# Second attention and the qkv projection in one block, and semaphores cleared by ranges

### What does this kernel compute?

```python
x = x + _layernorm(_L0_attn_ref(_layernorm(x), Wqg, Wkv, Wo, ls_iaw, ls_hws))
x = x + _layernorm(_L0_ffn_ref(_layernorm(x), gate_up_packed, gate_up_scales, down_packed, down_scales))
x = x + _layernorm(_L1_attn_ref(_layernorm(x), Wq, Wk, Wv, Wo))
x = x + _layernorm(_L1_ffn_ref(_layernorm(x), gate_w, up_w, down_w, gate_s, up_s, down_s))

def _L1_attn_ref(x, Wq, Wk, Wv, Wo):          # H, G = 32, 8; GS = 4; HD = 16
    q = (x @ Wq.T).reshape(b, s, G, GS, HD)
    k = (x @ Wk.T).reshape(b, s, G, HD)
    v = (x @ Wv.T).reshape(b, s, G, HD)
    scores = jnp.einsum('bqgjd,bkgd->bgjqk', q, k) / np.sqrt(HD).astype(np.float32)
    scores = jnp.where(mask, -jnp.inf, scores)
    w = jax.nn.softmax(scores, axis=-1)
    ctx = jnp.einsum('bgjqk,bkgd->bqgjd', w, v).reshape(b, s, D)
    return ctx @ Wo.T
```

### What was edited?

The second attention is no stage of its own: its instruction streams follow the down projection in the block of layer0, in the same PSUM banks and in SBUF regions that the earlier steps have left. The qkv projection of tiles 0 to 4 moves into the last steps of the down projection; tiles 5 to 7 are projected between the first fills and the first four chunks of pass1. The projected tiles 0 to 3 are kept in the upper slots of qkv (place). GpSimd writes the padding and builds the first group in two halves, the second one after the last projection. ScalarE waits for the stores of the last new tokens before it writes the first transposed operands, which lie in that memory. The qkv weights' raw words are loaded elsewhere, once the gate and up products are done. Each stage's end clears runs of neighbouring semaphore numbers by one instruction each.

```diff
+def place(t):
+
+    return (t + NT // 2) % NT
...
     def __exit__(self, *e):
         if e[0] is None:
-            for s in self.sems:
-                self.nc.sync.sem_clear(s)
+            numbers = sorted(s.num for s in self.sems)
+            for i, n in enumerate(numbers):
+                if i == 0 or numbers[i - 1] != n - 1:
+                    first = n
+                if i + 1 == len(numbers) or numbers[i + 1] != n + 1:
+                    self.nc.sync.sem_clear(range(first, n + 1))
             self.nc.all_engine_barrier()
...
-    def __init__(self, st, w_mem, raw_mem, K, src, ps, qkv, x_ready):
+    def __init__(self, st, w_mem, raw_free, K, src, ps, qkv, x_ready):
         w = [w_mem.sb(f"wqkv{i}", [P, KD, C1], F32R) for i in range(2)]
-        self.weights = SplitWeights(st, w, src.rearrange("(k p) c -> p k c", p=P), KD, C1, bufs=2, mem=raw_mem)
+        self.weights = SplitWeights(st, w, src.rearrange("(k p) c -> p k c", p=P), KD, C1, bufs=2, mem=w_mem)
+        self.raw_free = raw_free
         self.w, self.xT, self.ps, self.qkv, self.x_ready = w, K["xT"], ps, qkv, x_ready
         self.s_mm, self.s_q, self.s_kv = st.sem("mm"), st.sem("q"), st.sem("kv")
 
...
+        act.activation(self.qkv[:, place(t), 0:D], self.ps[t % 2][0][:], ACT.Copy).then_inc(self.s_q, 1)
...
+        dve.tensor_copy(self.qkv[:, place(t), D:C1], self.ps[t % 2][1][:, 0:C1 - D]).then_inc(self.s_kv, 1)
...
     def sync(self, sp, t):
+        if t == 0:
+            self.raw_free(sp)
         if 0 <= t < KD:
             self.weights.load_one(sp, t)
 
+    AT = {5: (0, 1), 6: (2,), 7: (3,), NT: (4,)}
+
     def tensor(self, pe, t):
...
+        for i in self.AT.get(t, ()):
+            self.project(pe, i)
...
     def scalar(self, act, t):
         if 1 <= t <= KD:
             self.weights.split_hi_one(act, t - 1)
...
+        for i in self.AT.get(t, ()):
+            self.read_q(act, i)
 
     def vector(self, dve, t):
         if 1 <= t <= KD:
             self.weights.split_lo_one(dve, t - 1)
...
+        for i in self.AT.get(t, ()):
+            if i < 4:
                 self.read_kv(dve, i)
...
-def layer1_heads(nc, st, K):
+def layer1_heads(nc, st, mem, late, K, qkv_proj, down, fill_ps, p1_ps, p2_ps, sum_ps):
...
+    ex = [[mem.sb(f"ex{c}{j}", [P, 512]) for j in range(GS1)] for c in range(RING)]
+    qa = [mem.sb(f"qa{e}", [P, NT, PAIR, P], F32R) for e in range(2)]
+    ka = [mem.sb(f"ka{e}", [P, NT, P], F32R) for e in range(2)]
+    va = [mem.sb(f"va{e}", [P, NT, 32]) for e in range(2)]
     qt = [[late.sb(f"qt{e}{p}", [P, N], F32R) for p in range(PAIR)] for e in range(TRIPLE)]
     kt = [late.sb(f"kt{e}", [P, N], F32R) for e in range(TRIPLE)]
...
+    mx = [mem.sb(f"mx{p}", [P, 2, NT, 2]) for p in range(PAIR)]
+    mm_ = mem.sb("m", [P, 2, NT])
+    sums = mem.sb("sums", [P, N])
+    causal = mem.sb("causal", [P, 512])
+    rden = mem.sb("rden", [P, HALF, GS1])
+    assert mem.at <= OTHER - NT * C1 and late.at <= 2 * HALF * 2 * N
...
+        if g < 0:
+            out += [(4, "k", 0, 0, 1), (4, "q", 0, 0, 1)]
...
-    FIRST = [(0, "k", 0, 0, 0), (0, "k", 0, 0, 1), (0, "q", 0, 0, 0), (0, "q", 0, 0, 1)]
+    FIRST = [(0, "k", 0, 0, 0), (0, "q", 0, 0, 0)]
+    EARLY = 4
     TAIL = [(0, "o", G1 - 1, 0, 0), (0, "o", G1 - 1, 0, 1)]
...
+            _, kind, g, p, h = x
+            if kind == "k":
+                pe.wait_ge(s_ka, g + 2 if g else h + 1)
+            if kind == "q":
+                pe.wait_ge(s_qa, g + 2 if g else h + 1)
...
+            if c == 0:
+                pe.wait_ge(*FREED["q", g, p, 0 if g == 0 and p == 0 else 1])
+            if c == EARLY and g == 0 and p == 0:
+                pe.wait_ge(*FREED["q", 0, 0, 1])
...
+                if g + 1 < G1 and (g >= 0 or n >= EARLY):
+                    pass1(g + 1, n // NP1, n % NP1)
...
+        qkv_proj.project(pe, 5)
+        for x in FIRST:
+            fill(x)
+        pe.wait_ge(down.s_xt_lo, NT)
+        pass1(0, 0, 0)
+        pass1(0, 0, 1)
+        qkv_proj.project(pe, 6)
+        pass1(0, 0, 2)
+        pass1(0, 0, 3)
+        qkv_proj.project(pe, 7)
+        for g in range(-1, G1):
+            turn(g)
...
+        qkv_proj.read_q(act, 5)
+        for p in range(2):
+            act.wait_ge(down.s_store[p], 16 * (NT // 2))
+        for x in FIRST:
+            read_fill(x)
+        qkv_proj.read_q(act, 6)
+        qkv_proj.read_q(act, 7)
+        for g in range(-1, G1):
+            turn(g)
...
+        def pads():
+            pool.wait_ge(down.s_lhs_lo, 2 * NT)
             for e in range(2):
                 spare = ka[e][:].rearrange("p t (h r) -> p t h r", h=2)
...
+                link(pool.memset(spare[:, :, :, MROW:ROWS].bitcast(F32), 0.0))
+                link(pool.memset(spare[:, :, :, MROW:MROW + 2].bitcast(F32), -1.0))
+                link(pool.memset(qa[e][:].rearrange("p t a (h r) -> p (t a h) r", h=2)[:, :, MROW:ROWS].bitcast(F32), 0.0))
+                link(pool.memset(va[e][:], 0.0))
+                link(pool.memset(va[e][:, :, HD1:HD1 + 1], 1.0))
...
+        pads()
+        for h in range(2):
+            pool.wait_ge(qkv_proj.s_q, HALF * (h + 1))
+            pool.wait_ge(qkv_proj.s_kv, HALF * (h + 1))
+            build(0, slice(HALF * (1 - h), HALF * (2 - h)))
+        for g in range(1, G1):
+            if g >= 2:
+                pool.wait_ge(s_fill, FILLED["m", g - 2, 1, 1])
+            build(g, slice(0, NT))
...
+    def vector(dve):
+        link = Chain(dve, s_dve)
+        dve.sem_inc(s_max, BANKS)
+        qkv_proj.read_kv(dve, 4)
+        for p in range(PAIR):
+            link(dve.memset(mx[p][:], -3.0e38))
+        dve.memset(causal[:, 0:512 - P], 0.0)
+        link(dve.tensor_copy(causal[:, 512 - P:512], mask_q[:]))
...
+                if g + 1 < G1 and (g >= 0 or n >= EARLY):
+                    maxima(g + 1, n // NP1, n % NP1)
+
+        qkv_proj.read_kv(dve, 5)
+        maxima(0, 0, 0)
+        maxima(0, 0, 1)
+        qkv_proj.read_kv(dve, 6)
+        maxima(0, 0, 2)
+        maxima(0, 0, 3)
+        qkv_proj.read_kv(dve, 7)
+        for g in range(-1, G1):
+            turn(g)
+        for x in TAIL:
+            output(x)
+
+    return tensor, scalar, gpsimd, vector
...
+                late_st = st.part("heads1" + tag)
...
-                qkv = QkvProjection(qkv_st, at(0, "qkv1", X), at(23552, "qkv1"), K, T["Wqkv1"], gu_ps, K["qkv"],
+                qkv = QkvProjection(qkv_st, at(0, "qkv1", X), lambda sp: sp.wait_ge(gu.s_mm, 4 * KI), K, T["Wqkv1"], gu_ps, K["qkv"],
...
+
+                late = Region(nc, X, "heads1" + tag, LATE)
+                heads1 = layer1_heads(nc, late_st, at(0, "heads1"), late, K, qkv, down, y_ps[0], [y_ps[1], *tr_ps], [*gu_ps[1], gu_ps[0][0]], gu_ps[0][1])
...
+                        heads1[0](pe)
...
+                        heads1[1](act)
...
                         down.vector(dve)
-
-            with Stage(nc, "heads1" + tag) as st:
-                K["late"] = Region(nc, X, "heads1" + tag, late.at - KD * N)
-                layer1_heads(nc, st, K)
+                        heads1[3](dve)
+
+                    @block.gpsimd
+                    def _(pool):
+                        heads1[2](pool)
```

More of the change, by code:

```diff
@@ L1526, in layer1_heads @@
     s_p2, s_exp, s_av, s_sum = st.sem("p2"), st.sem("exp"), st.sem("av"), st.sem("sum")
-    s_dve, s_pool, s_init = st.sem("dve"), st.sem("pool"), st.sem("init")
+    s_dve, s_pool = st.sem("dve"), st.sem("pool")
     P1 = []
@@ L1572, in layer1_heads @@
     FILL_ORDER = sorted(FILLED, key=FILLED.get)
[L1574 to L1581, removed]
-                if kind == "k":
[L1583 to L1628, removed]
@@ new lines, in tensor, with fill, pass1, pass2 @@
+    def tensor(pe):
+        pe.sem_inc(s_av, RING)
+        def fill(x):
+            _, kind, g, p, h = x
[3 more added lines that the diff above has]
+                pe.wait_ge(s_qa, g + 2 if g else h + 1)
+            if kind == "m":
+                pe.wait_ge(s_mq, PAIR * g + p + 1)
+            if kind == "o":
+                pe.wait_ge(s_sum, 2 * g + h + 2)
+            n = FILLED[x[1:]]
+            if n > 1:
+                pe.wait_ge(*FREED[FILL_ORDER[n - 2]])
+            for t in range(HALF):
+                tile, cols = h * HALF + t, slice(t * P, (t + 1) * P)
+                if kind == "k":
+                    tr = pe.transpose(fill_ps[:, cols].bitcast(F32R), ka[g % 2][:, place(tile), :], ident_r[:])
+                elif kind == "o":
+                    tr = pe.transpose(fill_ps[:, cols], sums[:, tile * P:(tile + 1) * P], ident[:])
+                else:
+                    tr = pe.transpose(fill_ps[:, cols].bitcast(F32R), qa[g % 2][:, place(tile), p, :], ident_r[:])
+            tr.then_inc(s_fill, 1)
+        def pass1(g, p, c):
+            i, lo, n, used = P1[c]
+            if c == 0:
[3 more added lines that the diff above has]
+            for h in range(2):
+                at = 2 * (NP1 * (PAIR * g + p) + c) + h
```

(282 more changed lines are left out.)

40 lines of the change are left out of this document (4 added, 36 removed).

### Where does the old version spend its time?

How to read it: one execution, slowest core, us unless ns; L and a number is a source line. 1 busy time by engine, 2 the same in 40 slices (tenths; PEclk the granted TensorE clock), 3 DMA queues, 4 the chain that set the end, 5 groups by cost and what they waited for, 6 DMA issues and landing times. The chain is left out here.

```text
span 3318.9 us, 51686 instructions
## 1 busy us (share of the span) xinstructions
PE 3084.9 (93%) x18400; PEld 2497.2 (75%) x18400; DVE 2134.5 (64%) x5271; ACT 1575.6 (47%) x2551; POOL 68.7 (2%) x122
## 2 busy tenths in 40 slices
PE   5999999999997999989969999999999979998898
PEld 4999999987776444468769999999878764444687
DVE  4677777776764677452647777777766646764525
ACT  3555555553232466642335555555532325666322
POOL 0000000000001011000000000000000010110000
PEclk9999999999998699889979999999999986999899
DMA  1000000012420000022200000000124200000321
GB/s 55 20 19 19 19 19 19 20 49 61 108 82 22 1 1 1 1 93 77 81 27 20 20 19 19 19 19 20 48 63 118 72 20 1 1 1 1 102 71 51
DMA packets 119019, 122.62 MB, mean 37 GB/s; under 512 B 24640, under 2 KB 82752, under 8 KB 118848
## 3 DMA queue, kind: packets, MB, share of 16 engines
q1 hardware_dynamic: 118848, 120.39, 12.2%
HBM read 103.59 MB, written 16.78 MB: 36 GB/s over the span
## 5 line engine op out<-in xcount | busy, mean ns | idle before, releaser
L677 PE MATMUL heads0b_fill<-heads0b_w,xT_hi 128*128 128x384 f32 x1024 | 265.7, 340 | 14.7 <-DVE heads0b_w L910 14.7
L677 PE MATMUL heads0a_fill<-heads0a_w,xT_hi 128*128 128x384 f32 x1024 | 266.2, 341 | 6.4 <-DVE heads0a_w L910 6.4
L716 PEld LDWEIGHTS heads0b_agg_ps<-heads0b_vn,heads0b_attn 128*128 128x128 f32 x2048 | 244.6, 192 | 15.1 <-DVE heads0b_attn L953 5.7
L716 PE MATMUL heads0b_agg_ps<-heads0b_vn,heads0b_attn 128*128 128x128 f32 x2048 | 250.9, 277 | 5.5 <-DVE heads0b_attn L953 3.4
L716 PEld LDWEIGHTS heads0a_agg_ps<-heads0a_vn,heads0a_attn 128*128 128x128 f32 x2048 | 244.1, 192 | 15.0 <-DVE heads0a_attn L953 5.4
L716 PE MATMUL heads0a_agg_ps<-heads0a_vn,heads0a_attn 128*128 128x128 f32 x2048 | 250.3, 277 | 5.2 <-DVE heads0a_attn L953 2.9
L953 DVE TENSOR_TENSOR heads0b_attn<-heads0b_aff 128x1024 f32<-128x1024 f32 x128 | 156.7, 1224 | 113.7 <-PE heads0b_agg_ps L716 68.3
L953 DVE TENSOR_TENSOR heads0a_attn<-heads0a_aff 128x1024 f32<-128x1024 f32 x128 | 156.7, 1224 | 113.6 <-PE heads0a_agg_ps L716 68.2
L1698 ACT ACTIVATE heads1a_ex<-heads1a_p 128x512 f32<-128x512 f32 (+3 forms) x384 | 167.8, 493 | 78.7 <-PE heads1a_p L1633 76.9
L1698 ACT ACTIVATE heads1b_ex<-heads1b_p 128x512 f32<-128x512 f32 (+3 forms) x384 | 167.7, 493 | 78.6 <-PE heads1b_p L1633 76.9
L677 PEld LDWEIGHTS heads0b_fill<-heads0b_w,xT_hi 128*128 128x128 f32 x1024 | 184.4, 190 | 16.3 <-DVE heads0b_w L910 14.9
(11 more groups left out here) (516 smaller groups left out, 6996.0 us busy)
## 6 DMA issues: line engine op xcount, KB each, us to landing
heads0a_w_raw<-in_Wkv SPq DMA_DIRECT2D x15, 384.0 KB, 4.2
heads0b_w_raw<-in_Wkv SPq DMA_DIRECT2D x15, 384.0 KB, 4.0
gu0a_raw_gu<-in_gu_words SPq DMA_DIRECT2D x11, 512.0 KB, 4.8
gu0b_raw_gu<-in_gu_words SPq DMA_DIRECT2D x11, 512.0 KB, 4.7
out0a_wo_raw<-in_Wo SPq DMA_DIRECT2D x16, 256.0 KB, 4.2
out0b_wo_raw<-in_Wo SPq DMA_DIRECT2D x16, 256.0 KB, 3.5
heads0a_w_raw<-in_Wqg SPq DMA_DIRECT2D x15, 256.0 KB, 3.5
heads0b_w_raw<-in_Wqg SPq DMA_DIRECT2D x15, 256.0 KB, 3.3
```

The lines of the kernel that those rows point to most:

```text
L677: mm = pe.matmul(out, xT[x][:, k, j * P:(j + 1) * P], w[y][:, k, :], start=(k == 0 and (x, y) == PAIRS[0]), stop=(k == KD - 1 and (x, y) = ...
L716: mm = pe.matmul(agg_ps[:, t, :], attn[j % 2][:, t * P:(t + 1) * P], vn[e][:, j, :], start=(j == 0 and t % HALF == 0), stop=(j == NT - 1), ...
```

### How fast was the old version?

| | |
|---|---|
| median of three timed runs | 3326.68 us (3302.21 to 3343.96) |
| profiled execution, its own time | 3320.67 us |
| span of the profile | 3318.9 us |
| TensorE busy | 3084.9 us (93% of the span) |
| VectorE busy | 2134.5 us (64%) |
| ScalarE busy | 1575.6 us (47%) |
| GpSimd busy | 68.7 us (2%) |
| mean granted TensorE clock | 0.947 of full |

### What was expected?

The prediction took the kernel around the change to be bound by a seam of 17.4 us per block, in two blocks. From 3326.68 us it took 30 (seam), 8 (clears) and 10 (clock), giving 3278 us, range 3245 to 3305.

### Faster or slower?

New time over old: 0.989, so faster.

The changed kernel took 3294.1 us (median of four runs, 3277.98 to 3305.91), the kernel before 3325.93 us. The ratio is 0.989, 95% interval 0.985 to 0.993, so it is about 36 us faster. The profiled execution has a span of 3276.2 us and a mean granted TensorE clock of 0.955; it was the fastest of the four.

A forecast was written before the change was run, and what follows sets the result against it.

The forecast's parts named there:

- the merge: Seam between layer0 and the second attention: net 15 us saved per block, 30 us in all.
- the clears: Stage ends: about 0.05 us per semaphore; the two ffn1 ends and two attention ends should give 8 us.
- takes out this barrier: Seam: the change removes the stage's end, where VectorE waits 6.43 us, within 17.4 us per block.
- The term put at nothing: Projections at the seam: the sum has no term for fills and chunks between projections delaying them.
- the chunks run early: Seam: four score chunks run between projections should give about 4 us, DVE being busy 12.30 of 15 us there.
- The way that the forecast named as the strongest against itself: Projections: store wait and half build hold TensorE some 12 us per block, clock falls earlier; about 3328 us, no separate chance.
- the wait for the stores or the half build: Before the first fills: ACT's wait for the last stores, with the half build, holds TensorE some 12 us per block.
- The clock term: Seam and score-only stretch: full TensorE clock would give some 16 us per block; 10 us counted for both blocks.
- The reason given: Score-only stretch: the clock falls anyway, since at full clock VectorE's maxima hold the stretch and leave TensorE half idle.

### Why was the prediction right, and where it was wrong?

**The time.** Forecast were 3278 us with a range of 3245 to 3305 us; measured were 3294.1 us. The direction and "within 2%" held. The gain was forecast as 48 us; it was 32 us by the medians, 36 us by the ratio. That the time came into a range of 60 us doesn't bear out its terms: the forecast counted 30 us for the merge, 8 us for the clears and 10 us for the clock, and the traces show some 9 us, 20 us and nothing.

**The main cause of the gain is the clearing in ranges.** With ranges put alone into the kernel before, the ratio was 0.9929 (0.9905 to 0.9953), some 23.5 us. The merge alone, with single clears, gave 0.9985 (0.9954 to 1.0016), nothing that can be measured. In the traces the ranges alone save 5.5 and 5.3 us at the two ends of layer0, 3.8 us at the end of ffn1a, 2.9 us at the end of the program, 0.8 us behind each attention and 0.4 us at the start, some 19.5 us in all; the merge leaves 4.7 us in block a and 4.4 us in block b.

**The step that failed: "takes out this barrier".** The prediction counted the 6.43 us of waiting at the seam as saved by the merge. Ranges alone took that wait to 0.96 us with the barrier in place. The merge alone moved it to the end of the attention, where the wait grew from 2.5 to 8.1 us. It was work of SyncE, done one semaphore at a time, and it was put off, not taken away. The prediction's 8 us for the clears was about right for the four ends that it counted, the two of the attention and the two of ffn1, which measured 8.3 us; it left out the two largest, those of layer0, which measured 10.8 us. Its 0.05 us for one clear was close to the 0.06 us measured.

**The term put at nothing: the delay of the projections.** The forecast took 17.4 us out of each block, put 6 us back and added 4 us for the chunks run early, net 15 us. From the last copy to the first row maximum over 512 columns the changed kernel took 5.4 us where the kernel before took 21.9 us, so 16.4 us went in block a, a little more than forecast. What the sum left out is that fills and chunks placed between projections delay the projections. Behind the projection of tile 5, TensorE spent 3.7 us on fills and two chunks and 1.6 us on two more chunks, and the projection of tile 6, in which the clock fell to 0.51 for 3.3 us, took 6.0 us where that of tile 5 took 4.3 us. These are 7.0 us; about 1 us had been won by projecting the first tiles earlier. The projections thus ended 6.0 us late in block a, and the net was 10.4 us there and 10.0 us in block b. With the three projections in one piece and this work behind them, it was 13.8 and 13.6 us. The way that the forecast named as the strongest against itself, work between the projections holding TensorE while the clock falls earlier, thus came true in part: not by the wait for the stores or the half build, behind which the first fills did not wait, but by the fills and chunks themselves, and at some 6 us per block, not 12.

**The clock term.** Forecast were 10 us of some 32 us that a full clock would give. From the first such row maximum to the first copy of the weighed sums both kernels took 54.4 us in both blocks: at the seam the clock gave nothing. That it would fall anyway was right. The reason given, that TensorE is left half idle among the row maxima, does not explain it all: in the changed kernel the clock was still at 0.50 at the start of the second pass, where TensorE was busy 27.0 of 27.9 us. What a full clock would be worth was probably put too high. With matmuls added so that TensorE stayed at 1.00 there in block b, the start of the second pass took 19.8 us instead of 27.9 us, 8 us; the score-only stretch gained nothing in that run, as the added matmuls themselves take time there. How long that stretch would take at 1.00 without them wasn't measured; as VectorE was busy for 21.1 of its 26.5 us, hardly more than 5 us could go, so some 13 us per block at most instead of 16 us, an estimate.

**The rest.** The two profiled executions differ by 42.7 us. The seams give 20.4 us of it and the ends outside the seams some 8 us. The other 14 us lie in stretches outside the seam. 8 us of them lie in the attention behind the first copy of the sums, which took 288.6 us in both blocks before and 284.6 and 284.3 us after. The changed kernel with single clears, whose instructions there are the same, took 300.4 and 295.1 us, with a mean clock of 0.87 against 0.95 in block a: that stretch varies by more than 8 us without any change of its instructions. Another 4 us lie between the end of the attention and the end of ffn1a, which took 257.2 and 256.7 us in the two kernels with single clears and 252.7 to 253.1 us in the four with ranges; why was not tested. The changed kernel's profiled run was the fastest of its four, which went from 3277.98 us at a mean clock of 0.955 to 3305.91 us at 0.945. The whole gain of 36 us (23 to 50 us by the interval) needs no more than the 29 us that the traces assign.

### What carries over to other kernels?

A wait at the end of a stage is to be taken apart before it is promised to a merge: here 91 single clears made up 5.5 of 6.4 us, and one instruction over a range took these away without any merge. Work moved ahead into a stream that is itself the bottleneck pays in delays of that stream; it belongs beside a wait that is left over, here that for GpSimd's last operands. A term for the clock should be taken from rows that show the same work at both levels.

### What was not expected of the hardware?

A clear of one semaphore took about 0.06 us at the end of layer0 (5.47 us for 90 fewer), and a clear of a range took 0.18 us for these 91 numbers and 0.21 us for 106, by SyncE's records in the traces of the kernel with ranges alone and of the changed kernel.

TensorE's clock stood at its lower level, 0.50 (1.2 GHz), while the engine was busy 9.75 of 10 us, from 1110 to 1120 us in the changed kernel (busy as the profile counts it, with modelled ends of the matmuls); and in the kernel with added matmuls it fell in block a at 1100 us, at the start of a second pass that ran at 1.00 in block b of the same execution. The Trainium skill, TensorE: Matmul & The Clock Gate, section "What's actually happening", has it that "the default state is throttled, and activity releases the throttle". Block b of that run agrees, 1.00 at 10.00 of 10 us busy; the window from 1110 to 1120 us does not, and there the measurement decides. What else separates the two stretches, these runs don't show.
